# Layer 0 of a two-layer graph network: the addition of the gathered rows moves to the front of VectorE's loop

**Profile.** How to read it: one execution, slowest core, us unless ns; L and a number is a source line. 1 busy time by engine, 2 the same in 40 slices (tenths; PEclk the granted TensorE clock), 3 DMA queues, 4 the chain that set the end, 5 groups by cost and what they waited for, 6 DMA issues and landing times. The chain is left out here.

```text
span 9011.6 us, 195307 instructions
## 1 busy us (share of the span) xinstructions
PE 5163.0 (57%) x44832; PEld 4253.5 (47%) x44833; DVE 5371.6 (60%) x19059; ACT 3622.7 (40%) x11244; POOL 6356.9 (71%) x7295
## 2 busy tenths in 40 slices
PE   0222222222688888888855545454544888766666
PEld 0111111111577777777744444444443666566665
DVE  6666666665777777777763222222222777777777
ACT  3000000000577777777732222222222555455554
POOL 1777777777377777777735777777777666677776
PEclk9999999999999999999975555555555888888888
DMA  4222222222333333333331222222222333366665
GB/s 152 57 56 56 56 56 56 57 56 53 115 108 79 78 78 78 78 79 79 78 36 61 79 79 80 80 79 79 79 79 81 72 72 71 73 158 158 155 157 152
DMA packets 904037, 762.90 MB, mean 85 GB/s; under 512 B 352949, under 2 KB 810868, under 8 KB 903989
## 3 DMA queue, kind: packets, MB, share of 16 engines
q1 hardware_dynamic: 692698, 392.17, 17.6%
q0 software_dynamic: 188224, 341.43, 13.1%
q10 hardware_dynamic: 23066, 28.74, 0.9%
HBM read 479.93 MB, written 281.95 MB: 85 GB/s over the span
## 5 line engine op out<-in xcount | busy, mean ns | idle before, releaser
L1021 POOL DMA_INDIRECT layer_bt<-table_b,layer_row x1708 | 1687.5, 988 | 651.2 <-issue 505.9
L1353 POOL DMA_INDIRECT rows_by_target<-send_msg,send_want x1708 | 1639.8, 960 | 667.5 <-issue 519.4
L591 POOL DMA_INDIRECT rows_by_source<-sort_edge,sort_row_i x1612 | 1563.9, 970 | 682.0 <-issue 485.6
L1417 PE MATMUL send_ps_x<-lut_x,send_hot_t 128*128 x5124 | 896.4, 364 | 1064.6 <-ACT send_msg L1378 1054.1
L1417 PEld LDWEIGHTS send_ps_x<-lut_x,send_hot_t 128*128 128x128 bf16 x5124 | 685.5, 139 | 1229.9 <-issue 1176.3
L1397 DVE COPY send_msg<-send_ps_x 128x384 f32<-128x384 f32 x427 | 238.0, 557 | 1580.6 <-DMA rows_by_target<-send_msg,send_want 1580.6
L552 PE MATMUL sort_pre<-sort_hot,earlier_b 128*128 128x392 bf16 x403 | 204.2, 507 | 1536.9 <-DVE sort_hot L490 1536.9
L1773 POOL TENSOR_SCALAR target_hot<-iota,target_dest 128x128 f32<-128x128 f32 x1353 | 842.4, 638 | 313.8 <-ACT target_dest L1786 301.7
L1199 PE MATMUL layer_ps_ag<-lut,layer_hot_t 128*128 x5124 | 866.9, 276 | 21.6 <-issue 6.6
L572 ACT ACTIVATE sort_edge<-sort_lo 128x12 f32 (+1 forms) x403 | 87.5, 217 | 1920.2 <-DMA sort_edge<-edge_attr 1874.4
L1873 PE MATMUL target_ps_sum<-target_msg_w,target_hot 128*128 128x128 f32 x3608 | 628.8, 327 | 354.3 <-ACT target_msg_w L1794 353.2
(11 more groups left out here) (236 smaller groups left out, 13029.3 us busy)
## 6 DMA issues: line engine op xcount, KB each, us to landing
target_msg<-rows_by_target SPq DMA_DIRECT2D x451, 256.0 KB, 3.1
weights_row<-rows_by_target SPq DMA_DIRECT2D x451, 136.0 KB, 2.6
layer_row<-rows_by_source SPq DMA_DIRECT2D x427, 140.0 KB
target_line<-sources_by_target SPq DMA_DIRECT2D x451, 128.0 KB, 3.1
sort_edge<-edge_attr SPq DMA_DIRECT2D x402, 140.0 KB, 2.4
layer_bt<-table_b,layer_row POOLq DMA_INDIRECT x1708
rows_by_target<-send_msg,send_want POOLq DMA_INDIRECT x1708, 2.4
rows_by_source<-sort_edge,sort_row_i POOLq DMA_INDIRECT x1612, 2.4
```

Source lines behind the costliest of these rows:

```text
L591: nc.gpsimd.indirect_dma_start(c.rows_s[:, :], bass.IndirectOffsetOnAxis(row_i[:, q, 0, j:j + 1], 0), edge[:, q, j, :], None).then_inc(edg ...
L1021: nc.gpsimd.indirect_dma_start(bt[:, q, j, :], None, c.tab_b[0:pl.n, :], bass.IndirectOffsetOnAxis(row_i[:, q, j, DST:DST + 1], 0)).then_i ...
L1353: nc.gpsimd.indirect_dma_start(c.rows_d[:, :], bass.IndirectOffsetOnAxis(want[:, q, j:j + 1], 0), msg[:, q, j, :], None).then_inc(sent[q], 16)
L1417: last = t_.matmul(ps_x[t][:, j, 0:W], hot_t[:, t, j * P:(j + 1) * P], c.lut_x[:, bass.ds(blocks[j // UNIT[0]] * (3 * W) + k * W, W)], sta ...
```

**Starting point.**

| | before |
|---|---|
| time, median of 3 (lowest to highest) | 9011.32 us (9010.74 to 9019.11) |
| the profiled execution's own time, its span | 9013.55 us, 9011.6 us |
| granted TensorE clock, mean over the span | 0.839 |
| busy over the span: POOL, DVE, PE, ACT | 6356.9, 5371.6, 5163.0, 3622.7 us |
| busy in 300 us of the edge pass (3000 to 3300): POOL, DVE, PE, ACT | 229.30, 228.43, 262.90, 223.12 us |
| granted clock in those 300 us | 1.00 |

**Computes.**

```python
ni = x[src]; nj = x[tgt]
fcat = concatenate([ni, nj, ni - nj, edge_attr[:, :65]], axis=1)
f = elu(fcat @ Wf + bf) * mask
a = tanh((ni @ Wq) * (f @ Wk) * scale @ Wa)
s = exp(a) / exp(segment_sum(a, src))[src]
aggr = segment_sum(s * f, src)
```

**Patch.**

`arguments` of group g+3 is called at the head of VectorE's iteration g, in front of `features` of group g+2, and no longer between its product and `add_sums`. Its waits, operands and buffers are the same, and so is every other engine's program.

```diff
@@ layer0_edges, VectorE's body(at) @@
                     def between(step):
                         if step == 0 and at.has(5):
                             sources(at, 5)
-                        if step == 1 and at.has(3):
-                            arguments(at, 3)
                         if step == 1 and at.has(0):
                             add_sums(at, blocks, 0)
 
+                    if at.has(3):
+                        arguments(at, 3)
                     if at.has(2):
                         features(at, 2, between)
                     else:
```

**Estimate beforehand.** The prediction took GpSimd's gathers to bound layer 0's edge pass, before and after the change. It added 1 or 2 us for the pass's later end to 9011 us, giving 9013 us, with a range of 8995 to 9050 us.

**Effect.** Run time went down by 0.55%.

The kernel takes 8963.21 us (median of 5, 8959.34 to 8964.89) where the one before takes 9011.32 us: a ratio of 0.9945, 95% interval 0.9931 to 0.996, so 48 us faster.

The account below looks back on a forecast made before the run.

Parts of the forecast that it names:

- GpSimd sets the pace of the pass: Layer 0's edge pass: 1708 gathers of 988 ns plus issue, 5.14 us a group, 427 groups about 2,194 us.
- does not see the move: Layer 0's edge pass: GpSimd needs the addition only to free one of four buffers, some three periods later.
- For a faster kernel I see no way: GpSimd's row shows nothing that VectorE holds up; chance 0.07 for faster by over 0.2%.
- The new loop between VectorE and TensorE: Lookup, addition, clipping and product must fit one period: 4.86 us with hops, against 5.14 us, 0.28 us to spare.
- The later end of the pass: Last group comes out about 1.5 us later, as the previous group's clipping and product run behind the last addition.
- The way to a slower kernel: Hops and TensorE's drain cost 0.65 us, loop takes 5.31 us, kernel 9084 us; chance 0.19 for slower by over 0.2%.

**Why the prediction was wrong.**

The main cause of the 48 us: a gather that GpSimd starts while VectorE's clip is running is held until the clip ends. The clip is the operation behind the exponential, and it reads two operands from SBUF, the on-chip memory. The new order moves it to a place in GpSimd's rhythm where it holds gathers for 25.4 us in all and no longer for 65.3 us. What all 1708 gathers take over their usual 945 ns, the held time, fell with it from 75.3 to 37.4 us. With the clip's second operand read from PSUM, the memory of TensorE's results, both orders took the same: 8937.56 us with the addition in its old place and 8939.1 us in the new one. The other 6 us or so that the two traces differ by between first and last gather are shorter pauses, which no run explains.

- **GpSimd sets the pace of the pass.** Right. In the 300 us from 3000 us on it ran 233 gathers before and 237 after, each behind little but its own issue of 0.30 us, and the time follows the gathers: from first to last they took 2221.8 us before and 2177.6 us after, 44.2 us of the 54.2 us between the two profiled spans.
- **GpSimd's pace "does not see the move"**, because it needs VectorE's addition only to free a buffer. Wrong, and this is the step that failed. The prediction multiplied a mean of 988 ns by 1708 and took it as GpSimd's own cost. It was a mixture: 1467 gathers of about 945 ns, 128 of over 1300 ns, and some between. A gather that is not held takes 945 ns, four with their issue make about 5.0 us and not 5.14, and most of the rest was VectorE's clip (65.3 of 75.3 us). GpSimd hardly waited for a buffer, as the prediction said (0.3 us for the addition, once); it was held inside its own instruction, which the profile counts as busy. So "For a faster kernel I see no way" rested on a view of idle time, and idle time cannot show this.
- **The hold itself** is shown by taking one SBUF operand away. A held gather stands at a point about 128 ns into its work. 217 gathers came to that point under a clip of two SBUF operands, and took 1245 ns on average (147 of them held, 70 that had started first free); under a clip of one SBUF and one PSUM operand 219 came to it, and took 944 ns. The Trainium skill, SBUF — State Buffer, section "Who interferes with whom", states that a VectorE instruction with two SBUF inputs contends with a GpSimd instruction that reads SBUF, and that with at most one SBUF input (outside the two-port modes) it does not. The traces agree, with these 1245 and 944 ns.
- **The new loop between VectorE and TensorE** (addition, clip, product, lookup, next addition) **fits into one period.** Right, in size too. It was estimated at 4.86 us, with 0.2 us for two semaphore hops that no row stood behind. In the trace after, the medians are 2.11 us from the addition's start to the product's end, 0.25 to the lookup, 2.42 for the lookup and, where the addition follows at once, 0.04 to 0.10 to the addition: 4.82 to 4.88 us. It did not set the pace, but against the gathers' real 5.0 us the room was 0.12 to 0.18 us and not 0.28. The addition after waits for the lookup 95 times (100.3 us), and for the gathered rows 298 times.
- **The later end of the pass**, put at 1.5 us, was 3.1 us in the traces (from the last gather's start to the last product's end 13.1 us before, 16.2 us after), and does not show beside the 48 us.
- **The way to a slower kernel**, a loop longer than the gathers, did not happen. When VectorE's three small operations on the row fields (which unpack a group's loaded edge rows) were put between the addition and the clip, the loop came level with the gathers, and that kernel was the fastest of all, 8927.98 us: the addition then waited for the gathered rows 12 times in 427, 15 gathers had their instant under the clip, and held time was 4.2 us. Why the gathers settle there was not tested.
- **The addition's place as such** brings nothing that shows. With the clip's second operand in PSUM both orders took the same. With the addition in its old place, and the three small operations on the row fields ahead of the clip, the kernel took 8950.86 us (0.9926 of the time before, where the change made 0.9945), with a held time of 23.3 us. The idle time of GpSimd that row loads ended differs by 12 us between the kernels before and after, but GpSimd's whole idle time only by 4.8 us.
- What stays open: 10 to 13 us were held with the clip out of the way. Nearly all of the gathers over 960 ns end some 817 ns after the end of one of VectorE's one-hot comparisons (139 of 140 with the addition in its old place), which points to these, but no run took them away.

**What to carry to other kernels.**

Before a mean time is multiplied by a count, look at its spread: a median of 945 ns under a mean of 988, with a longest of 1661, says that something holds some of them, and the timeline of one long instance names it. Where GpSimd issues gathers one behind the other, as here, a large VectorE operation with two SBUF operands can cost by where it falls among them. One operand in PSUM, where the data allows it, took this clip's cost away (65.3 us before, under 0.1 us with it), while reordering only shifted it. Any reordering of VectorE's loop moves that phase, so a gain or a loss from one can be an accident of it. The gain here came that way.

**What the runs showed of the hardware that was not expected.**

- An indirect gather of 128 rows takes 945 ns (median) when it is left alone. One that starts under a clip with two SBUF operands ended 811 to 847 ns after the clip's end, whether it was held for 17 or for 537 ns.
- The hold works both ways. A gather that starts up to 22 ns ahead of the clip's recorded start, or up to 35 ns behind it, can go first; it then takes its 945 ns, and the clip ends 722 to 725 ns after the gather's start, up to 757 ns long in place of 682 (38 clips before, 11 after). With the clip's second operand in PSUM no clip took over 690 ns. So such a gather holds the clip by 75 ns at most, though it runs on beside it.
- The hold is seen only as a longer busy time of GpSimd (1687.5 us for the gathers before, 1649.0 us after); no wait is recorded for it. The clip as such is hardly longer with both operands in SBUF: 682 ns (median) in the kernel before, 679 ns with the second one in PSUM.
- VectorE's one-hot comparisons (128x128, one SBUF matrix against a column of scalars, written to SBUF) seem to hold gathers too, but shortly: in the kernel before 87 gathers over 960 ns end some 817 ns after one, and were held 5.8 us in sum. No run isolated this.
